# One of sixteen input loads is issued as 68 and 60 rows in place of 128

### Which function is being tuned?

```python
xi = x[:, IDX_I, :]                                # 4096 x 496 x 64
xj = x[:, IDX_J, :]
out = jnp.einsum('bpd,ped->bpe', xi, W) * xj       # W is 496 x 64 x 64
```

### What does the change do?

Half 0 of tile 4, one of the sixteen loads of x, is issued as two DMAs, rows 0 to 67 and rows 68 to 127, one behind the other on the same queue. Each adds 16 to the half's semaphore, so the counts that VectorE and TensorE wait for are 16 higher for this half from tile 4 on. All other loads and all stores are as they were.

```diff
--- before.py
+++ after.py
@@ -142,6 +142,16 @@
         def half(h):
             return slice(h * DIM, (h + 1) * DIM)
 
+        def x_load_rows(t, g):
+
+            if (t, g) != (TILES // 2, 0):
+                return [slice(0, P)]
+            return [slice(0, 68), slice(68, P)]
+
+        def x_count(t, g):
+
+            return 16 * sum(len(x_load_rows(u, g)) for u in range(t + 1))
+
         @block.sync
         def _(sp):
             for s in range(STORES):
@@ -161,8 +171,9 @@
             def load_x(t, g):
                 if t:
                     act.wait_ge(step_done, (t - 1) * N_STEPS + load_free[g] + 1)
-                act.dma_start(x_t[:, g * LOAD_SLABS:(g + 1) * LOAD_SLABS, :].rearrange("p m b -> p (m b)"),
-                              x_dram[t, g]).then_inc(x_loaded[g], 16)
+                for r in x_load_rows(t, g):
+                    act.dma_start(x_t[r, g * LOAD_SLABS:(g + 1) * LOAD_SLABS, :].rearrange("p m b -> p (m b)"),
+                                  x_dram[t, g, r]).then_inc(x_loaded[g], 16)
 
             for g in range(LOADS):
                 load_x(0, g)
@@ -183,7 +194,7 @@
                     if q == 0 and s >= STORE_SLOTS:
                         dve.wait_ge(stored[s % STORE_SLOTS], 16 * (s // STORE_SLOTS))
                     while x_seen <= max(slabs_read(step)) // LOAD_SLABS:
-                        dve.wait_ge(x_loaded[x_seen], 16 * (t + 1))
+                        dve.wait_ge(x_loaded[x_seen], x_count(t, x_seen))
                         x_seen += 1
                     dve.wait_ge(step_ready, t * N_STEPS + o + 1)
                     at = (s % STORE_SLOTS * STORE_BLOCKS + q) * COLS
@@ -215,7 +226,7 @@
                         banks = (0, 1)
                         lower, upper = step[1:3]
                     while x_seen <= max(lower, upper) // 2 // LOAD_SLABS:
-                        pe.wait_ge(x_loaded[x_seen], 16 * (t + 1))
+                        pe.wait_ge(x_loaded[x_seen], x_count(t, x_seen))
                         x_seen += 1
                     while t == 0 and w_seen <= w_load_end[o]:
                         pe.wait_ge(w_loaded[w_seen], 16)
```

### What did one profiled run look like?

The page is one execution under the profiler, slowest core; times in us unless marked ns, Lnnn a source line. Parts: engine busy times, 40 slices in busy tenths (PEclk is TensorE's granted clock), DMA queues, the critical chain, the costliest instruction groups (busy, mean ns, idle before and its releaser), DMA issues.

```text
span 1325.1 us, 9614 instructions
## 1 busy us (share of the span) xinstructions
PE 1162.7 (88%) x4096; PEld 327.4 (25%) x4096; DVE 1181.3 (89%) x1088; POOL 0.2 (0%) x4
## 2 busy tenths in 40 slices
PE   6999989988898798988889979899899998899890
PEld 2222222222222222222222222222222222222220
DVE  5999989989899798998999979899899998899991
POOL 0000000000000000000000000000000000000000
PEclk9999989999999998999999989999999998999995
DMA  9999999999999999999999999999999999999995
GB/s 394 435 428 431 432 425 431 437 423 425 434 433 433 424 428 428 433 432 424 428 432 433 434 424 427 432 431 433 424 426 431 433 434 421 426 437 429 435 432 247
DMA packets 21355, 562.40 MB, mean 424 GB/s; under 512 B 2368, under 2 KB 2368, under 8 KB 3392
## 3 DMA queue, kind: packets, MB, share of 16 engines
q1 hardware_dynamic: 17856, 520.10, 91.5%
q10 hardware_dynamic: 3456, 41.68, 7.5%
HBM read 41.68 MB, written 520.09 MB: 424 GB/s over the span
## 4 chain that ended last, share of the span: by engine, by line
DMA 59%; DVE 35%; issue 3%; PE 1%; DVEq 0%; ACTq 0%
DMA out_laid<-store_ring 59%; DVE store_ring L196 31%; DVE store_ring L192 4%; DMA w_t<-in_w 1%; PE products L225 1%; DVEq L125 0%; ACTq L164 0%
## 5 line engine op out<-in xcount | busy, mean ns | idle before, releaser
L225 PE MATMUL products<-x_t,w_t 64*128 64x512 f32 x4096 | 1162.7, 654 | 130.1 <-DVE store_ring L196 104.8
L196 DVE TENSOR_TENSOR store_ring<-products,x_t 128x1024 f32<-128x1024 f32 x960 | 1096.0, 1216 | 113.5 <-DMA out_laid<-store_ring 98.3
L225 PEld LDWEIGHTS products<-x_t,w_t 64*128 64x128 f32 x4096 | 327.4, 190 | 964.6 <-DVE store_ring L196 865.0
L192 DVE TENSOR_TENSOR store_ring<-products,x_t 64x512 f32<-64x512 f32 x128 | 87.8, 686 | 2.0
L249 POOL MEMSET const-bfloat16-1.0<- 128x1 bf16 x1 | 0.1, 102 | 0.0
L249 POOL MEMSET const-uint8-127<- 128x1 uint8 x1 | 0.1, 102 | 0.0
L249 POOL MEMSET const-float32-0.0<- 128x1 f32 x1 | 0.1, 99 | 0.2 <-issue 0.2
L249 POOL MEMSET const-float32-1.0<- 128x1 f32 x1 | 0.1, 99 | 0.0
## 6 DMA issues: line engine op xcount, KB each, us to landing
out_laid<-store_ring SPq DMA_DIRECT2D x124, 4096.0 KB, 30.3
x_t<-in_x ACTq DMA_DIRECT2D x16, 2048.0 KB, 20.1
w_t<-in_w ACTq DMA_DIRECT2D x8, 992.0 KB, 20.6
```

Of the source, the lines that this page charges most:

```text
L192: last = nc.vector.tensor_tensor(store_ring[half(h), at:at + COLS], products[half(h), slot, h * COLS:(h + 1) * COLS], x_t[half(h), m, :], ...
L196: last = nc.vector.tensor_tensor(store_ring[:, at:at + 2 * COLS].rearrange("p (q b) -> p q b", q=2), products[:, slot, :].rearrange("p (q ...
L225: last = nc.tensor.matmul(products[:, slot, banks[h] * COLS:(banks[h] + 1) * COLS], w_t[half(h), at:at + P], x_t[half(h), sender // 2, :], ...
```

### How fast was the old version?

| | |
|---|---|
| time, median of 3 (lowest to highest) | 1326.93 us (1326.91 to 1327.14) |
| the profiled execution's own time | 1326.91 us |
| its span | 1325.1 us |
| mean granted clock of TensorE, share of full speed | 0.962 |
| TensorE matmuls busy | 1162.7 us (88%) |
| VectorE busy | 1181.3 us (89%) |
| moved by DMA | 562.40 MB, 424 GB/s over the span |

### What was predicted before the run?

The prediction took the kernel to be bound by its DMA engines where the change acts. It added 8 us, thirteen more rows on four engines, to 1326.9 us for 1335.0 us, range 1332.0 to 1337.0.

### What happened to the run time?

Change in run time: -0.15%.

| | before | after |
|---|---|---|
| time, median of 22 (lowest to highest) | 1326.95 us (1326.78 to 1327.31) | 1324.99 us (1324.52 to 1325.87) |
| span of the profiled execution | 1325.1 us | 1323.2 us |
| the profiled execution's own time | 1326.91 us | 1325.03 us |

The ratio is 0.9985, with a 95% interval of 0.9978 to 0.9991. The kernel became faster by 2 us, where 8 us slower had been forecast. The ranges of the two kernels don't touch.

A forecast was written before the change was run, and what follows sets the result against it.

The forecast's parts named there:

- 68 rows go over four engines and 60 over fifteen, so four carry 21 rows, eleven carry four and one none.: Split load of tile 4: dealt in equal row counts, four engines carry 13 rows more than before.
- A row costs 0.61 to 0.63 us on its engine.: Queue 10: a 16 KB row costs 0.625 us, at the store queue's price 0.611; thirteen rows are 7.9 to 8.1 us.
- None of the sixteen has slack, since their mean share is 1.00.: From 600 to 1292 us: the DMA engines' mean busy share is 1.00, so none of the sixteen has slack.
- Every store needs all its rows, so the four loaded engines set when slots come free, and can't recover the delay.: Stores in the ring: with three queued behind the one landing, the four engines don't run dry and can't recover 8 us.
- The sum, 8 us more.: Whole kernel: 1326.9 us plus 8 us for thirteen rows more on four engines gives 1335 us.
- The late load hides behind the queued stores.: Split load of tile 4: lands 39 us after issue; a wait of a few microseconds hides behind the queued stores.
- The strongest way to no slowdown was an even deal of the rows.: Split load: no engine gets more than one or two rows too many, 1327.5 to 1328.2 us; chance of same 0.13.

### Why was the prediction wrong?

The main cause of the measured outcome: the sixteen DMA engines don't run at one pace. One of them needs 9.89 us for its eight rows of a store where others need 9.67, ends the last store 8.2 us after the next engine, and so sets the end of the kernel. The split gave this engine four rows of the load in place of eight. That takes 4 x 0.61 = 2.4 us from it, and the time fell by 2.0 us (1326.95 to 1324.99 us). It isn't the engine that got no rows: 120 and 8 rows leave one without rows too, and the kernel took 1328.74 us. With the rows dealt so that it gets 12 in place of 8 (40 and 88 rows) the kernel took 1329.84 us, 2.9 us more; with the same eight rows as before, but in two DMAs (64 and 64 rows), it took 1327.68 us, not less.

Point by point:

- *68 rows go over four engines and 60 over fifteen, so four carry 21 rows, eleven carry four and one none.* Right: the two parts have 19 small packets, one for each engine that takes part, where the whole load had 16, and their engines ended in groups of eleven, four and four. That the four of the second group are the four of the first agrees with the Trainium skill ("DMA: Bandwidth & Descriptors", section "Why a DMA increments its semaphore by 16 and not by 1"), which says that the lowest-numbered engines are used; the trace names no engine.
- *A row costs 0.61 to 0.63 us on its engine.* Right: the kernels with 4 and with 12 rows on the last engine differ by 4.85 us, 0.61 us a row.
- *None of the sixteen has slack, since their mean share is 1.00.* This step failed. A mean share of 1.00 says that the engines were busy, not that they had come equally far: an engine that is ahead is busy with the next store. The engines' ends in the last store, which were in the trace of the kernel before, lie 15.8 us apart: fourteen had a lead of 11.0 to 15.8 us on the last one, one of 8.2 us. From 1300 us to the end of the kernel before the mean share was 0.44, as most engines had nothing left to move.
- *Every store needs all its rows, so the four loaded engines set when slots come free, and can't recover the delay.* The first half held only for a while: at store 62 the last landing was 2.0 us later than before. But the slow engine went on losing 0.2 us with each store between loads, was behind the four from about store 100 of 124 on, ended the last store 1.4 us after the latest of them (1322.8 us for 1321.4) and 1.9 us earlier than before. Four slots of stores let the engines drift apart by the 15.8 us seen in the last store (17.0 us with 40 and 88 rows), so here the others' loads count only once they use up that lead, and the end is the total work of the slowest one.
- *The sum, 8 us more.* It added the 13 rows to the wrong engine. Where two loads were split, so that the four carry 26 rows more, the kernel took 1332.84 us: the delay showed then, because it was larger than their lead. Two loads split cost 5.9 us where one had brought 2.0.
- *The late load hides behind the queued stores.* Right as far as the runs show: the load landed 43.5 us after its issue, where 39 us were forecast, and 22.6 us later than before; TensorE waited 5.3 us for it, and the kernel still ended earlier.
- *The strongest way to no slowdown was an even deal of the rows.* It was the wrong rival: the deal was uneven, and the way to a faster kernel, rows taken from the engine that ends last, was not among those weighed.

What stays open: why this engine's rows take 1227 to 1255 ns and not 1213, and what the second DMA itself costs. Two DMAs of 64 rows took 0.8 us more than one of 128 by the medians (1327.68 for 1326.90 us), and the slow engine's end in the profiled execution moved by only 0.3 us.

### What carries over to other kernels?

A mean DMA share of 1.00 doesn't say that all engines end together: before rows are counted as cost, look at the single increments of the last transfer's semaphore, and see which engine ends last and by how much. With a ring of four transfers the end was here the slowest engine's total, so work moved between engines counts only by what it adds to or takes from that one, until another engine's lead is used up. The row counts here that 16 doesn't divide (68, 60, 40, 88, 120 and 8) were dealt unevenly, for good or ill: one such load made the kernel 2.0 us faster, and two of the same kind made it 5.9 us slower.

### What did the runs show of the hardware that was not expected?

- One DMA engine was slower than the others in the same queue and for the same row size: 1227 to 1255 ns for a row of 32 KB where another took 1213, over nearly the whole kernel. In the last store the latest engine came 8.2 us after the next in the kernel before, 10.1 to 11.9 us after it in the three kernels with 64 and 64, 40 and 88, and 120 and 8 rows, and 1.4 us after it in the changed kernel.
- Its slowness isn't a fixed rate of that engine. In the kernel before its last three stores landed 9.66 to 9.68 us apart, where 9.8 to 9.9 had been the rule between stores alone, while the other fifteen were still storing (they ended from 1308.9 to 1316.5 us), and its last rows started 1.21 us apart (1319.361, 1320.570, 1321.779 us). The change of pace comes after store 120 landed at 1295.6 us; VectorE's last multiplication ended at 1296.7 us and the last store was issued at 1296.8 us. In the kernels with 64 and 64, 40 and 88, and 120 and 8 rows the last three stores were as quick (9.65 to 9.70 us), and VectorE ended between 1297.0 and 1300.3 us. So the slow pace ended about when computing and issuing did, and not with the other engines' transfers; no run tells which of them it hangs on.
- A load of 128 rows that went as 68 and 60 had its first two increments at 0.7 and 2.1 us after the issue at 607.0, long before any row had landed; eleven came 12.9 to 14.3 us after it and the last 43.5 us after.
